# Six chunks normed and gated ahead instead of five, and the search for the experts' thresholds spread over one pass more

**Profile.** One profiled execution on the slowest core, in us unless ns is written; L12 is line 12 of the kernel. 1 busy time (PEld: TensorE's weight loads), 2 busy tenths in 40 slices (PEclk: granted clock), 3 DMA queues, 4 the chain that ended last, 5 costly groups with the idle time before them and its releaser, 6 DMA issues.

```text
span 1997.5 us, 39467 instructions
## 1 busy us (share of the span) xinstructions
PE 1942.1 (97%) x16707; PEld 1565.7 (78%) x16707; DVE 1159.3 (58%) x1657; ACT 647.2 (32%) x953; POOL 596.1 (30%) x410
## 2 busy tenths in 40 slices
PE   7999999999999999989999999999999999999997
PEld 5787777777777777777888888888888888888886
DVE  7666678787778887777454346344543463435311
ACT  3323333332344443323332232332322323323321
POOL 2454545545444444532211220212112202121111
PEclk9999999999999999999999999999999999999999
DMA  7444456555532222134443343532433334324311
GB/s 196 113 129 129 125 166 176 156 166 174 153 95 81 86 83 81 62 99 138 109 136 85 77 107 90 127 79 59 136 84 77 103 92 126 79 59 135 64 22 21
DMA packets 170608, 213.61 MB, mean 107 GB/s; under 512 B 31712, under 2 KB 103776, under 8 KB 170464
## 3 DMA queue, kind: packets, MB, share of 16 engines
q1 hardware_dynamic: 143456, 152.82, 26.8%
q0 software_dynamic: 14336, 33.56, 9.3%
q10 hardware_dynamic: 12672, 25.17, 3.4%
HBM read 127.08 MB, written 51.38 MB: 89 GB/s over the span
## 4 chain that ended last, share of the span: by engine, by line
PE 51%; DVE 1%; ACT 1%; SPq 1%; DMA 0%; issue 0%; POOL 0%; POOLq 0%
PE ps_e L59 17%; PE ps_e L60 17%; PE ps_e L61 17%; PE ps_e L157 1%; SPq L197 0%; DMA raw<-in_w 0%; ACT w_hi L1745 0%; DVE w_lo L1858 0%; DVE x_f L145 0%; DVE xn L1864 0%; POOL out_rows L1709 0%; DVE hm L1890 0%; DVE xgt_lo L1869 0%; DVE hot_v L136 0%; ACT x_res L1777 0%
## 5 line engine op out<-in xcount | busy, mean ns | idle before, releaser
L59 PE MATMUL ps_e<-xgt_hi,w_hi 128*128 128x512 f32 x1024 | 403.6, 394 | 0.1
L61 PE MATMUL ps_e<-xgt_hi,w_lo 128*128 128x512 f32 x1024 | 398.5, 389 | 0.0
L60 PE MATMUL ps_e<-xgt_lo,w_hi 128*128 128x512 f32 x1024 | 398.5, 389 | 0.0
L1890 DVE TENSOR_TENSOR hm<-ps_e,silu 128x512 f32<-128x512 f32 x128 | 88.4, 691 | 459.1 <-PE ps_e L61 458.2
L1709 POOL DMA_INDIRECT out_rows<-x_res,idx x64 | 100.6, 1572 | 429.8 <-ACT x_res L1777 415.4
L61 PEld LDWEIGHTS ps_e<-xgt_hi,w_lo 128*128 128x128 f32 x1024 | 192.2, 188 | 40.4
L59 PEld LDWEIGHTS ps_e<-xgt_hi,w_hi 128*128 128x128 f32 x1024 | 192.3, 188 | 38.3 <-DVE xgt_lo L1869 0.3
L60 PEld LDWEIGHTS ps_e<-xgt_lo,w_hi 128*128 128x128 f32 x1024 | 192.4, 188 | 37.8
L186 POOL DMA_INDIRECT x_in<-xn_rows,idx x64 | 77.1, 1204 | 479.2 <-DVE idx L178 307.5
L59 PE MATMUL ps<-xt_hi,wqk_hi 128*128 128x512 f32 x512 | 208.2, 407 | 4.5 <-issue 2.5
L1765 ACT ACTIVATE h_hi<-hm 128x512 fp32r<-128x512 f32 x128 | 80.9, 632 | 387.4 <-DVE hm L1890 385.0
(11 more groups left out here) (194 smaller groups left out, 3395.8 us busy)
## 6 DMA issues: line engine op xcount, KB each, us to landing
x_f<-in_w SPq DMA_DIRECT2D x48, 512.0 KB
raw<-in_w SPq DMA_DIRECT2D x48, 512.0 KB
x_res<-in_x SPq DMA_DIRECT2D x16, 1024.0 KB, 5.6
xn<-x_in SPq DMA_DIRECT2D x256, 64.0 KB, 2.0
pt<-pn_sb SPq DMA_DIRECT2D x248, 64.0 KB
out_rows<-x_res ACTq DMA_DIRECT2D x15, 1024.0 KB
xn_rows<-xt_plain SPq DMA_DIRECT2D x9, 1024.0 KB, 4.3
x_in<-xn_rows SPq DMA_DIRECT2D x28, 256.0 KB, 4.3
```

Of the source, the lines that this page charges most:

```text
L59: nc.tensor.matmul(out, w_hi, x_hi, start=start, stop=False)
L60: nc.tensor.matmul(out, w_hi, x_lo, start=False, stop=False)
L61: return nc.tensor.matmul(out, w_lo, x_hi, start=False, stop=stop)
L1890: v.tensor_tensor(hm[:, m % 2, :], ps[:, 2 * (m % 2) + 1, :], silu[:, m % 2, :], ALU.mult).then_inc(hm_ready, 1)
```

**Timings so far.**

| what | value |
|---|---|
| median of 3 runs | 2001.4 us (2001.19 to 2004.64) |
| the profiled execution's own time | 1999.27 us |
| its span | 1997.5 us |
| TensorE busy | 1942.1 us (97%) |
| VectorE busy | 1159.3 us (58%) |
| ScalarE busy | 647.2 us (32%) |
| GpSimd busy | 596.1 us (30%) |

**Reference program.**

```python
xn = _layernorm(x)
# attention: windows of 64 rows, 16 heads of 32
attn = softmax(q @ k.T * scale + rel_pos_bias)
a = (attn @ v) @ proj_w + proj_b
# experts: E = 8, capacity = 8192 / 8 = 1024
scores = (xn @ Wg.T).T
top_vals, token_idx = top_k(scores, capacity)
token_w = softmax(top_vals)
h = silu(xg @ W1.T) * (xg @ W3.T)          # xg = xn[token_idx]
y = (h @ W2.T) * token_w
out = x + a + zeros.at[token_idx].add(y)
```

**Change tried.** Chunk 10 joins the chunks done ahead. The loads and norms ahead move from passes 4 to 8 to passes 1 to 6, and the turning and gating from passes 5 to 9 to passes 2 to 7; passes 1 to 8 now norm only up to chunk 9 on their own. The search begins in pass 9. A table gives the places of its rounds: three rounds in pass 9, four each in passes 10 to 12 (places 2 to 5; place 1 stays empty), the last at place 2 of pass 13. The two steps of the choice stay at places 4 and 5 of pass 13, and the steps of pass 14 stay where they are. Where a place is empty, TensorE no longer waits for the bias sum there.

```diff
-FAR = 11
-LEAD = 7
+FAR = 10
+LEAD = 9
 HUNT = FAR - 1
...
+        PLACES = [(HUNT, n) for n in (3, 4, 5)] + [(c, n) for c in range(HUNT + 1, NCH - 3) for n in (2, 3, 4, 5)]
+        PLACES += [(NCH - 3, n) for n in (2, 4, 5)]
+
         def slot(c, n):
 
-
-            return 5 * (c - HUNT) + n - 3
+            return PLACES.index((c, n)) if (c, n) in PLACES else -1
...
                 i = slot(c, n)
-                pe.wait_ge(s_ready, G * c + (0, 0, 0, 1, 2, 3)[n])
+                if i >= 0 or c == NCH - 2:
+                    pe.wait_ge(s_ready, G * c + (0, 0, 0, 1, 2, 3)[n])
                 if 1 <= i <= READ_BASE:
                     pe.wait_ge(bank_read, i)
```

**Predicted.** The prediction took TensorE to bound passes 1 to 14 and summed 3.1 - 1.1 - 1.9 - 0.7 + 1.1 = +0.5 us on 2001.4, forecasting 2002 us, no change that matters, range 1997 to 2007.

**Outcome.** About level: a run takes 0.16% less time than it did.

The changed kernel takes 1998.11 us (median of 14 runs, 1995.06 to 2001.39) against 2001.3 us before (median of 14): a ratio of 0.9984 with a 95% interval of 0.9976 to 0.9992, so some 3 us less.

The account below looks back on a forecast made before the run.

Parts of the forecast that it names:

- TensorE bounds the passes: In passes 1 to 14 TensorE hardly idles, so what counts is how much longer a pass is than its products.
- products and rounds stay the same: The change was said to leave the products and the 16 rounds of the search as they are.
- one more pass working ahead adds 3.1 us: Passes 1 to 14: one plain pass of 52.5 us becomes one working ahead of 55.6 us, +3.1 us.
- a search pass saves the gate's 1.1 us: One plain pass more joins the search passes with no gate of its own; a gate's products take 1.07 us, so -1.1.
- most of the search's excess goes with its rounds and stays: Of 22.9 us of search in five passes, over bare passes of about 51.4 us, most was to stay.
- VectorE's backlog at the first two places of a pass: Where places 1 and 2 follow closely, waits could go: 1.9 us for top values, perhaps 0.7 for attention's low parts.
- The added wait for ScalarE's counts: The round at place 4 waits for these counts, in four passes instead of three: +1.1 us.
- The wait for the top values: In pass 11, a wait of 1.85 us that could go: -1.9 us.
- wait for the attention's low parts: Of 3.8 us of this wait, perhaps 0.7 us could go.
- pass 1 might stall under the extra load: Slower case: pass 1's extra load and norm fall on a queue still storing first rows; part of about 2008.5 us.
- the kernel would end faster, at about 1996 us, if five rounds a pass are what overfills VectorE: Faster case, search passes: several of the 22.9 us of search go; faster by over 0.2% had chance 0.18.

**Why the prediction of no change was wrong by three microseconds.**

**The cause.** The search's rounds now stand where they cost less. Four of them moved: one from the first of the five places in each of passes 11 to 13, and one from the third place of pass 13, just ahead of the choice of each expert's rows. Against the kernel before, the three passes that they left are shorter by 1.34, 1.22 and 2.65 us, 5.2 together; the pass with four rounds that is added takes 53.76 us, 2.64 more than the 51.12 that a pass without any round took. The difference, 2.6 us, is about the 2.7 us that passes 2 to 14 became shorter, and most of the 3.2 us measured.

What a round at the first place costs is shown. With that place left empty in the three passes of the kernel before, three rounds less, the passes took 1.34, 1.25 and 0.98 us less, the first two just the 54.93 and 53.7 us of the changed kernel, and the time fell from 2001.11 us to 1995.66. With five rounds put back into the changed kernel's passes the search took 2.0 us more, about half of it by a fallen clock; with six chunks ahead and the old search the time was 1999.78 us, not to be told from before. The other 1.67 us of pass 13 go with the round ahead of the choice: with no round the pass took 52.88 us, with one, at the second place, 53.13, with that and the third place filled 54.80, with all three 55.78.

Why the first place is dear was followed in one stretch. TensorE gives a pass four stretches between score products. In a pass without rounds (pass 9 of the kernel with six chunks ahead and the old search) VectorE waits for the exponentials in each, 2.51 us in the first three and 1.42 in the last, and the preparation of one round about fills such a gap. In the first stretch a round at the first place has its result taken just ahead of the preparation for the second place. That finds no gap: the softmax chain on VectorE, from row maximum to sum of exponentials, took 5.51 us in place of 4.73, and TensorE's stretch 13.55 in place of 12.99. This is 0.56 of the 1.22 us of pass 12; 0.63 more fell in its third stretch, by a way that was not followed, and nor was the chain behind pass 13's choice.

**That TensorE bounds the passes, and that products and rounds stay the same: right.** TensorE was busy for 1942.1 us before and 1942.4 after, and its share of 97% shows nothing of the gain; the distance between score products does. Taking no account of that share follows the Trainium skill, Perfetto Trace Analysis, section "Identifying the Most-Contended Engine", which calls the busy share of matmuls no good measure of how near a kernel is to its limit. The traces agree: in passes 2 to 14 the share was 97.2% in both kernels (695.50 of 715.78 us and 693.25 of 713.05), while single passes differ by up to 2.65 us.

**That one more pass working ahead adds 3.1 us: this step failed, and it is the larger part of the miss.** The prediction took 55.6 us for such a pass, the mean of five, and set it against 52.5 for a plain one; but 3.4 us of those five were two idle gaps of TensorE, 1.36 and 2.05 us, for which the profile names no engine. They do not come with each pass: the changed kernel has two again, 1.52 and 0.82 us, in six passes. Six passes take 331.66 us, 53.71 more than the five, where 55.6 was reckoned: +1.2 us in place of +3.1, and 1.9 us of the miss. Without those gaps such a pass takes 54.9 us in either kernel. The size is known roughly: executions of other kernels with the same passes took 330.8 to 331.2 us for six of them and 276.39 for five in place of 277.95, which would make the term between +0.4 and +2.8 us, below 3.1 each time.

**That a search pass saves the gate's 1.1 us: about right.** A pass with neither gate nor search was put at 51.4 us and took 51.12.

**That most of the search's excess goes with its rounds and stays: this step failed too.** The prediction reckoned 22.9 us of search over bare passes before. It expected VectorE's backlog at the first two places of a pass to shrink, which is in part what happened, but took off only 1.5 us in all: 1.9 and 0.7 less waiting, 1.1 more. On the same base of 51.4 us the excess became 20.0, that is 2.9 us less: the other 1.4 us of the miss. The added wait for ScalarE's counts was well put (1.0 us for 1.1). The wait for the top values fell by 1.05 us, not by 1.9. What was missed is that a round costs more than waits with a name show: 1.22 us came off pass 12, where TensorE had no wait for VectorE of that size, and 2.65 off pass 13, of which the named wait for the attention's low parts was 1.42 and that for the rows to be finished 0.4.

**That pass 1 might stall under the extra load: it did not.** It took 52.30 us, and 52.32 before.

**That the kernel would end faster, at about 1996 us, if five rounds a pass are what overfills VectorE: nearer the truth than the forecast, but not by VectorE's share of a pass.** With 1.5 us more of VectorE in each round, a four-round pass that had room by its share (45 us busy of 54) became longer by 5.2 us or more. The stretches count, not the pass. Under that load the kernel with four rounds to a pass took 2019.51 us and the one with six chunks ahead and five rounds to a pass 2023.41, apart by more than either spread.

**The sum.** +1.2 for the pass ahead, -1.1 for the gate, -2.9 for the search: -2.8, where +0.5 had been reckoned and passes 2 to 14 showed -2.73. The time lies inside the predicted range of 1997 to 2007 us; what failed is the direction, by these two terms. The measured median moved by 3.2 us, with an interval of some 1.6 to 4.8, so the remaining half microsecond says nothing. TensorE's clock may have a part in the median: the runs of the changed kernel were granted 0.9945 of full clock on average and 33 runs of the kernel before 0.9935. But two other kernels that had the long wait of 1.9 us for the top values show both values (0.9944 with six ahead and the old search, 0.9935 with the changed kernel's search at five rounds to a pass), so what the clock gave is open.

**What to carry to other kernels.**

Side work that was slipped into this software pipeline had its room in the gaps of the dependency chain, one gap at a time. In another kernel, count how many side steps fall between two products of the bounding engine, and measure one link of the chain (here maximum to sum) with none, one and two of them, before reading anything from an engine's busy share. Price a side step at its place by the distance between fixed marks of the bounding engine, not by the waits that carry its name. And take one-off gaps out of a stage's mean before multiplying it by another number of passes.

**What the runs showed of the hardware.**

**A short VectorE instruction on two inputs can be ten times longer beside GpSimd.** The step in which VectorE makes the three candidates of a round, on 128x3 integers, took 1.49 us in the changed kernel from 617.07 to 618.56, and 0.15 us at 600.97:

```profile
600.97 0.15 DVE L1322 SCALAR_TENSOR_TENSOR thr<-pattern,key 128x3 int32<-128x3 int32 x1
```

Beside the short one GpSimd stood idle; its last instruction had ended at 600.31. Over the long one it ran this instruction, to 618.54:

```profile
616.63 1.91 POOL L515 TENSOR_TENSOR s_sb<-s_sb,s_max 128x1024 f32<-128x1024 f32 x1 [1.44 <-DVE s_max L1218]
```

The profile counts this as busy time. The step that takes the round's result shows the same: at 625.11 it ran 0.95 us and ended at 626.06 with a GpSimd instruction (626.04), and elsewhere it took 0.16. So of the 4.3 us for which this round held VectorE, 2.1 us were such standing. The Trainium skill, SBUF — State Buffer, section "Who interferes with whom", says that a VectorE instruction with two SBUF inputs contends with a GpSimd instruction that reads SBUF. By that rule the short step waits for the other's end, and the trace agrees: both ended within 0.02 us. In the first stretch of pass 12 of the kernel before, which holds steps of two rounds, they pay it once: the step that takes the result of place 1 ran 1.58 us, to 671.55, with GpSimd at work until 671.53, and the preparation for place 2 behind it took 0.15.

**A wait of 1.9 us or more was followed by a lower clock in four of five executions, one of 0.8 us in none of three.** After the wait for the top values TensorE's granted clock in the next 6.5 us or so was 0.74 in the kernel with six chunks ahead and the old search (wait 1.88 us), 0.75 in the changed kernel with five rounds to a pass (1.86 us), and 0.74 in the two kernels with three comparisons more in each round (2.39 and 2.36 us). In the first two, products that take 0.39 us at full clock took 0.63 for some time, at 1.2 in place of 2.4 GHz. The profiled execution of the kernel before, with 1.85 us, kept 1.00, and so did the changed kernel, as it is and with TensorE's waits at the empty places put back, and the kernel before with the first place left empty (0.80 to 0.82 us). The windows behind that wait, of the kernel with six ahead and the old search, and of the one before (the first number after the window is its length; then busy us and instructions of each engine; behind POOL's the granted clock):

```profile
623.54:630.00 6.46, 6.46 (x82) 5.25 (x83) 6.24 (x9) 0.99 (x3) 1.90 (x1) 0.74 0.54 129
```

```profile
624.23:630.00 5.77, 5.77 (x86) 4.84 (x87) 5.54 (x7) 1.01 (x3) 1.91 (x1) 1.00 0.44 119
```

The lower clock cost the kernel with six ahead and the old search 1.57 us between two score products (14.97 against 13.40), of which 0.5 came back later in the pass. Whether the kernel before loses it in a good part of its executions was not measured.
